# Pads made by GpSimd, a start put in another order, and rows of layer 2 loaded from inside layer 1

**Profile.** One profiled execution on the slowest core, in us unless ns is written; L12 is line 12 of the kernel. 1 busy time (PEld: TensorE's weight loads), 2 busy tenths in 40 slices (PEclk: granted clock), 3 DMA queues, 4 the chain that ended last, 5 costly groups with the idle time before them and its releaser, 6 DMA issues. The chain is left out here.

```text
span 1319.4 us, 30831 instructions
## 1 busy us (share of the span) xinstructions
PE 1200.7 (91%) x9780; PEld 967.4 (73%) x9780; DVE 838.8 (64%) x2809; ACT 491.8 (37%) x1155; POOL 443.2 (34%) x419
## 2 busy tenths in 40 slices
PE   4999999998799998999999899998899998999995
PEld 3677789986566665898787777776566665889994
DVE  5888734436677877443565588864567676755663
ACT  3655421113455655311111245544455654311110
POOL 1134632221224342733122156621134342522321
PEclk9999999997899999999999899998999999999998
DMA  9400345321312101367465200000123111355533
GB/s 272 153 18 35 103 139 158 127 78 58 131 57 75 42 35 46 110 206 232 147 204 162 82 17 1 1 1 25 57 81 98 34 42 42 97 114 146 147 59 88
DMA packets 89884, 122.72 MB, mean 93 GB/s; under 512 B 11329, under 2 KB 67009, under 8 KB 89473
## 3 DMA queue, kind: packets, MB, share of 16 engines
q1 hardware_dynamic: 50880, 57.50, 14.3%
q10 hardware_dynamic: 25632, 34.85, 7.9%
q0 software_dynamic: 13248, 28.81, 7.8%
HBM read 82.67 MB, written 40.56 MB: 93 GB/s over the span
## 5 line engine op out<-in xcount | busy, mean ns | idle before, releaser
L430 DVE TENSOR_REDUCE mha_nmax<-bank 128x2 f32<-128x512 f32 x256 | 170.2, 687 | 118.0 <-PE bank L579 94.4
L1692 PEld LDWEIGHTS bank<-f_xT,f_up 128*128 128x128 f32 x1840 | 217.6, 192 | 9.8 <-issue 5.1
L1692 PE MATMUL bank<-f_xT,f_up 128*128 128x128 f32 x1840 | 221.5, 276 | 0.9 <-DVE f_xT L1521 0.5
L320 ACT ACTIVATE l_took<-bank 128x512 f32<-128x512 f32 x256 | 139.0, 598 | 136.3 <-PE bank L587 136.3
L579 PE MATMUL bank<-l_took,mha_q 32*128 32x256 f32 x1024 | 148.7, 408 | 38.2 <-DVE mha_nmax L430 27.7
L1701 PE MATMUL bank<-f_down,f_hT 128*128 128x256 f32 x712 | 171.7, 382 | 4.2 <-DVE f_hT L1560 1.9
L579 PEld LDWEIGHTS bank<-l_took,mha_q 32*128 32x128 f32 x1024 | 91.3, 188 | 79.0 <-DVE mha_nmax L430 50.6
L587 PE MATMUL bank<-l_took 32*128 32x256 f32 x1024 | 145.2, 405 | 0.7 <-ACT l_took L320 0.7
L1701 PEld LDWEIGHTS bank<-f_down,f_hT 128*128 128x128 f32 x712 | 127.5, 190 | 22.4 <-DVE f_hT L1564 4.3
L1379 POOL DMA_INDIRECT yout<-f_y,f_to x56 | 69.0, 1232 | 185.2 <-DVE f_y L1600 80.6
L1442 ACT ACTIVATE f_hT<-bank,f_b 128x128 f32<-128x128 f32 x126 | 39.4, 363 | 223.0 <-PE bank L1692 223.0
(11 more groups left out here) (329 smaller groups left out, 2422.8 us busy)
## 6 DMA issues: line engine op xcount, KB each, us to landing
f_up<-in_W ACTq DMA_DIRECT2D x23, 512.0 KB, 4.6
l_took<-rows SPq DMA_DIRECT2D x76, 132.0 KB
f_down<-in_W ACTq DMA_DIRECT2D x18, 512.0 KB, 5.9
l_took<-rows SPq DMA_DIRECT2D x21, 264.0 KB
f_up<-in_W SPq DMA_DIRECT2D x9, 512.0 KB, 5.6
ring<-yout SPq DMA_DIRECT2D x8, 512.0 KB, 3.9
mha_ctxT<-in_ctxT SPq DMA_DIRECT2D x16, 256.0 KB, 2.9
f_down<-in_W SPq DMA_DIRECT2D x6, 512.0 KB, 6.9
```

Of the source, the lines that this page charges most:

```text
L320: act.activation(probT[:, n % SLOTS, :, :].rearrange("p c s -> p (c s)"), transposed_in(n)[:, :], ACT.Exp, scale=-1.0).then_inc(prob_ready, 1)
L430: vector.tensor_reduce(nmax[:, p, :, at], ps_s[n % 2][:, :].rearrange("p (k s) -> p k s", s=S), AX.X, ALU.min).then_inc(max_ready, 1)
L1692: ins = pe.matmul(into, up[q][i][:, c, m * P:(m + 1) * P], xT[:, c, :], start=c == 0, stop=c == DC - 1)
```

**Timings so far.**

- time, median of 3 (lowest, highest): 1319.08 us (1318.0, 1320.67)
- the profiled execution's own time: 1321.13 us
- its span in the trace: 1319.4 us
- busy TensorE matmul / weight load: 1200.7 / 967.4 us
- busy VectorE / ScalarE / GpSimd: 838.8 / 491.8 / 443.2 us
- mean granted TensorE clock: 0.978

**Reference program.**

```
x = x + attention_0(layernorm(x), ctx, mask)    # 4 query heads, one key/value head; rmsnorm gain (1 + scale)
x = x + experts_0(layernorm(x))                 # 8 experts, top 2
x = x + attention_1(layernorm(x), ctx)          # 16 heads of 16, 4 x 512 rows of 256
x = x + layernorm_affine(r + fused(r)), r = layernorm(x)   # 8 experts, top 2, the second sees the first's output
x = x + mlstm_2(layernorm(x), ctx, ctx)
x = x + mixing_2(layernorm(x))
x = x + attention_3(layernorm(x), ctx)          # 16 heads of 16
x = x + experts_3(layernorm(x))                 # 8 gated experts, top 2
```

**Patch.** In the 16-head attentions the pads are made by GpSimd, in its program's turn of batch 1, instead of by VectorE. In layer 0 VectorE normalizes the first batch ahead of the scaling of the weights, scales them in the order in which they are used, and counts them off one by one; TensorE runs 10 small matmuls ahead of the first transposes and 16 behind them, whose result nobody reads. The first three loads of layer 2 are issued at the end of layer 1's SyncE program, into the buffer that layer 1 had used for the rows of layer 0, and layers 0 to 2 share one outer scope, so that one clearing of semaphores with its barrier between layers 1 and 2 is gone.

```diff
@@ mha_block, gpsimd_program, loop over b
             if b >= 5:
                 rt.scatter(pool, b - 5)
+            if b == 1:
+                early.make_pads(pool)
@@ mha_block, vector_program, loop over u (b, s = divmod(u, 8))
-            if s == 3 and b == 1:
-                early.make_pads(vector)
@@ Early
-    def make_pads(self, vector):
+    def make_pads(self, eng):
         lo, _ = CONST["pads"]
         trash, none, beside = (self.G.consts[:, lo + k:lo + k + 1] for k in range(3))
-        self.lay_pads_in(vector)
-        vector.memset(self.rows[:, :, :], 0.0).then_inc(self.cleared, 1)
+        self.lay_pads_in(eng)
+        eng.memset(self.rows[:, :, :], 0.0).then_inc(self.cleared, 1)
...
@@ moe_block, sync_program
         if leaving:
             for b in range(2):
                 leaving.load(sync, b)
+        if fusing:
+            for b in range(FUSED_RING):
+                fusing.load_fused(sync, b)
@@ Handed
-    def __init__(self, nc, G, ctx, sems):
+    def __init__(self, nc, G, ctx):
...
+        self.fused = self.ring[:, :, :, :, :].rearrange("p b i k d -> p (b i k d)")[:, 0:FUSED_RING * TPB * D].rearrange(
+            "p (b k d) -> p b k d", k=TPB, d=D)
...
+    def load_fused(self, eng, b):
+        eng.dma_start(self.fused[:, b % FUSED_RING, :, :],
+                      self.yout[S * b:S * (b + 1), :].rearrange("(i p) d -> p i d", p=P)).then_inc(self.fused_in[b % FUSED_RING], 16)
@@
-def l0_and_l1(nc, G, a):
+def l0_to_l2(nc, G, a):
     with ExitStack() as ctx:
-        handed = Handed(nc, G, ctx, semaphores(nc, ctx, "l01_"))
+        handed = Handed(nc, G, ctx)
         l0(nc, G, a, handed)
         l1(nc, G, a, handed)
+        l2(nc, G, a, handed)
@@ l0_attention, vector_program
         moments_in(0)
+        normalize(0)
         vector.wait_ge(G.landed["att0"], 16 * 4)
         step(vector.tensor_scalar(gain[:, :], gain[:, :], 1.0, None, ALU.add))
-        for c in range(DC):
-            for part in (w[:, 0, c, :], wk[:, c, :], wv[:, c, :]):
-                ins = vector.tensor_scalar(part, part, gain[:, c:c + 1], None, ALU.mult)
-        ins.then_inc(scaled_w, 1)
-        normalize(0)
+        for part in (wk, w[:, 0], wv):
+            for c in range(DC):
+                ins = vector.tensor_scalar(part[:, c, :], part[:, c, :], gain[:, c:c + 1], None, ALU.mult)
+            ins.then_inc(scaled_w, 1)
@@ l0_attention, tensor_program
+        for _ in range(10):
+            pe.matmul(ps_s[0][:, 0:P], ident, ident, start=True, stop=True)
         turn(0)
+        for _ in range(16):
+            pe.matmul(ps_s[0][:, 0:P], ident, ident, start=True, stop=True)
         pe.wait_ge(scaled_w, 1)
         project_k(0)
+        pe.wait_ge(scaled_w, 2)
         project_q(0)
...
+        pe.wait_ge(scaled_w, 3)
         project_v(0)
@@ l2, sync
-                after(sync, z_added, b - RING + 1)
-                sync.dma_start(fused[:, b % RING, :, :], ...)
-            arrive(0)
+                sync.wait_ge(z_added, b - RING + 1)
+                handed.load_fused(sync, b)
...
-                if 0 < b < RING:
-                    arrive(b)
```

More of the change, by code:

```diff
@@ L1035, in bind @@
         self.ps_h = ((PS[7], PS[6]), (PS[2], PS[3])) if self.glu else ((PS[6],), (PS[7],))
-    def make_pads(self, vector):
+    def make_pads(self, eng):
         lo, _ = CONST["pads"]
         trash, none, beside = (self.G.consts[:, lo + k:lo + k + 1] for k in range(3))
-        self.lay_pads_in(vector)
-        vector.memset(self.rows[:, :, :], 0.0).then_inc(self.cleared, 1)
-        vector.wait_ge(self.cleared, 1)
+        self.lay_pads_in(eng)
+        eng.memset(self.rows[:, :, :], 0.0).then_inc(self.cleared, 1)
+        eng.wait_ge(self.cleared, 1)
         for k in range(self.T):
-            vector.tensor_scalar(self.rows[:, k, TOK:TOK + 1], trash, float(R * (9 + k)), None, ALU.add)
+            eng.tensor_scalar(self.rows[:, k, TOK:TOK + 1], trash, float(R * (9 + k)), None, ALU.add)
             if self.boost:
-                ins = vector.tensor_scalar(self.rows[:, k, TO:TO + 1], beside, float(2 * R * (2 + k)), None, ALU.add)
+                ins = eng.tensor_scalar(self.rows[:, k, TO:TO + 1], beside, float(2 * R * (2 + k)), None, ALU.add)
             else:
-                ins = vector.tensor_copy(self.rows[:, k, TO:TO + 1], none)
+                ins = eng.tensor_copy(self.rows[:, k, TO:TO + 1], none)
         ins.then_inc(self.pads_made, 1)
@@ L1219, in __init__, with moe_block @@
         self.marked, self.staged = s("marked"), s("staged")
-def moe_block(nc, G, ctx, sems, took, name, rt, early, weights, biases, affine=None, laid=None, leaving=None, first=False):
+def moe_block(nc, G, ctx, sems, took, name, rt, early, weights, biases, affine=None, laid=None, leaving=None, fusing=None, first=False):
     GLU, BOOST, SUMMED = biases is None, affine is not None, laid is not None
@@ L1449, in scalar_program, with lay_pads @@
             give(act, 1)
-    def lay_pads(vector):
+    def lay_pads(eng):
         lo, _ = CONST["pads"]
@@ L1456, in lay_pads @@
         for pad in tiles:
-            ins = vector.memset(pad[:, :], 0.0)
+            ins = eng.memset(pad[:, :], 0.0)
         ins.then_inc(zeroed, 1)
-        vector.wait_ge(zeroed, 1)
+        eng.wait_ge(zeroed, 1)
         for p in range(len(passes)):
             for k in range(2):
-                vector.tensor_scalar(pads[p][k][:, TOK:TOK + 1], trash, float(R * k), None, ALU.add)
+                eng.tensor_scalar(pads[p][k][:, TOK:TOK + 1], trash, float(R * k), None, ALU.add)
                 if BOOST and p == 0:
-                    ins = vector.tensor_scalar(pads[p][k][:, TO:TO + 1], beside, float(2 * R * k), None, ALU.add)
+                    ins = eng.tensor_scalar(pads[p][k][:, TO:TO + 1], beside, float(2 * R * k), None, ALU.add)
                 else:
-                    ins = vector.tensor_copy(pads[p][k][:, TO:TO + 1], none)
+                    ins = eng.tensor_copy(pads[p][k][:, TO:TO + 1], none)
     def vector_program(vector):
@@ L1717, in shared @@
     return sems, ctx.enter_context(nc.sbuf_tensor(name + "took", [P, NT, 2, D], F32))
+FUSED_RING = 3
 class Handed:
-    def __init__(self, nc, G, ctx, sems):
+    def __init__(self, nc, G, ctx):
         self.yout = G.yout
@@ L1726, in __init__ @@
         self.share = ctx.enter_context(nc.sbuf_tensor("ring_share", [P, 2, NT], F32))
-        self.landed = [sems(f"ring{r}_landed") for r in range(2)]
+        self.landed = [ctx.enter_context(nc.semaphore(f"ring{r}_landed")) for r in range(2)]
+        self.fused = self.ring[:, :, :, :, :].rearrange("p b i k d -> p (b i k d)")[:, 0:FUSED_RING * TPB * D].rearrange(
+            "p (b k d) -> p b k d", k=TPB, d=D)
+        self.fused_in = [ctx.enter_context(nc.semaphore(f"fused{r}_in")) for r in range(FUSED_RING)]
+    def load_fused(self, eng, b):
+        eng.dma_start(self.fused[:, b % FUSED_RING, :, :],
+                      self.yout[S * b:S * (b + 1), :].rearrange("(i p) d -> p i d", p=P)).then_inc(self.fused_in[b % FUSED_RING], 16)
     def load(self, eng, b):
@@ L1757, in l1 @@
         attend = mha_block(nc, G, ctx, sems, took, "mha1", a["ctxT"], rt, early, handed)
-        experts = moe_block(nc, G, ctx, sems, took, "f1_", rt, early, (a["W1_1"], a["W2_1"]), (a["b1_1"], a["b2_1"]), affine=a["affine1"])
+        experts = moe_block(nc, G, ctx, sems, took, "f1_", rt, early, (a["W1_1"], a["W2_1"]), (a["b1_1"], a["b2_1"]), affine=a["affine1"], fusing=handed)
         in_one_block(nc, G.PS, rt, attend, experts)
@@ L2247, in l0_attention, with l2 @@
     return Programs(sync_program, gpsimd_program, scalar_program, vector_program, tensor_program)
-def l2(nc, G, a):
+def l2(nc, G, a, handed):
     HEADS, DH = 4, 64
@@ L2259, in l2 @@
     LAG = 1
-    RING = 3
+    RING = FUSED_RING
     X, PS, name = G.X, G.PS, "l2_"
@@ L2266, in l2 @@
         ctxT = sb("ctxT", [P, B, DC, S])
-        fused, gamma = sb("fused", [P, RING, TPB, D]), sb("gamma", [P, D])
+        fused, gamma = handed.fused, sb("gamma", [P, D])
         z_stats, z_moments = sb("z_stats", [P, 2, TPB, 6]), sb("z_moments", [P, B, TPB, 2])
         z_var, z_rstd = sb("z_var", [P, B, TPB]), sb("z_rstd", [P, B, TPB])
-        fused_in, gamma_in = [sem(f"fused{r}_in") for r in range(RING)], sem("gamma_in")
+        fused_in, gamma_in = handed.fused_in, sem("gamma_in")
         z_ready, z_root, z_added = sem("z_ready"), sem("z_root"), sem("z_added")
@@ L2319, in arrive @@
             def arrive(b):
-                after(sync, z_added, b - RING + 1)
-                sync.dma_start(fused[:, b % RING, :, :], G.yout[S * b:S * (b + 1), :].rearrange("(i p) d -> p i d", p=P)).then_inc(fused_in[b % RING], 16)
-            arrive(0)
+                sync.wait_ge(z_added, b - RING + 1)
+                handed.load_fused(sync, b)
             sync.dma_start(gamma[:, :], a["affine1"][:, 0:D]).then_inc(gamma_in, 16)
@@ L3014 @@
 LAYERS = (
-    l0_and_l1,
-    l2,
+    l0_to_l2,
     l3,
```

**Forecast.** TensorE is busy for nine tenths of the span, so time is won only where it idles or runs slowly. Terms of 3.5, 6 and 2 us sum to 11.5, lowered to 10: 1309 us, range 1303 to 1315.

**Effect.** The edit hardly moved the run time (-0.4%).

The changed kernel takes 1311.89 us (median of 20 runs, 1308.0 to 1318.55) against 1317.59 us (20 runs, 1309.11 to 1321.11) for the kernel before, measured beside it. The ratio is 0.996, 95% interval 0.9946 to 0.9974: faster by about 5.3 us (0.004 x 1317.6), between 3.4 and 7.1 us. Each ratio in this document is estimated from all runs of the two kernels and is not the quotient of their medians, from which it differs by up to 0.002.

The account below looks back on a forecast made before the run.

Parts of the forecast that it names:

- the start: Layer 0: normalizing and transposing fall into the wait for weights, 26 spare matmuls raise the clock; 3.5 us off.
- the pads: Layers 1 and 3: without VectorE's pads, waits of 3.15 and 1.28 us and 2.5 us of slow matmuls go; 6 us off.
- the border: Between layers 1 and 2: the load leaves before the barriers and one barrier goes; 2 us off.
- the mask cast: Layer 0's start: ScalarE's mask copy holds the first projection to about 13 us.
- some of it will be taken back by waits behind: Whole kernel, no place named: later waits take back part of the 11.5 us, leaving 10.
- the statistics' wait of 2.17 us: Border of layers 1 and 2: the last 2.17 of 8 us before the fused rows' first statistics wait for the load.
- The way to the other side: GpSimd's slow pads delay normalization and stretch VectorE's extremes, spare matmuls delay the first projection: 1323 us; chance of slower 0.04.

Follow-up runs that it names:

- the start alone: The kernel before with only layer 0's new VectorE order and the spare matmuls: 1315.83 us, ratio 0.9959 (0.9931 to 0.9988).
- The border alone: The kernel before with only the three early loads of fused rows ending layer 1's SyncE program and one scope less: 1321.21 us, ratio 1.0003.

**Why the prediction was right in direction and range and too high in its sum.**

The forecast was 1309 us, 10 us off, in a range of 1303 to 1315; measured were 1311.89 us and a gain of 5.3 us (3.4 to 7.1), about half of it; of the distance to 1319.08 us, from which the forecast started, 1.5 us are that the kernel before took 1317.59 us in the runs beside the changed one. What the change did, by distances inside the traces of before and after: the start -3.25 us, the pads in layer 1 -5.93, in layer 3 -1.37, the end of layer 1's attention +3.51, the border +0.96. The sum is -6.1 us, and the timed gain agrees with it. Against the forecast's terms the border is off by 3.0 us, what was given back behind the pads by 2.0, the pads themselves by 1.3 the other way, the start by 0.3. The other 6.8 us between the two spans lie outside these distances; from 910 to 930 us, for one, the granted clock was 0.83 before, and 1.00 in the same part of the execution after.

**The main cause of the measured gain** is the pads' move off VectorE, worth 3.8 us net inside the traces, and beside it the new start, worth 3.25 us. With the pads' move alone the kernel took 1316.51 us against 1319.5, a ratio of 0.996 (0.9934 to 0.9986); with everything but it 1316.52 us against 1318.02, 0.9995 (0.9975 to 1.0016); with the start alone 1315.83 us against 1319.5, 0.9959 (0.9931 to 0.9988). The gains of the single parts add up to more than the whole, so the shares come from the traces and not from these times. In the trace TensorE's waits for VectorE's row extremes at the pads, 3.15 us in layer 1 and 1.28 us in layer 3, are gone.

**The start: 3.5 us forecast, 3.25 measured.** The forecast was that normalizing and transposing would fall into the wait for the weights, with the mask cast holding the first projection to about 13 us as the next limit. Both fell into that wait, and the first scores began at 20.69 us instead of 23.94. But the step behind the cast was wrong: the cast and the weights let the projection start at 13.0 us, and it started at 14.58, because TensorE was at the spare matmuls, put there to raise the clock, from 11.01 to 14.75. They did raise it (the first projection took 1.03 us instead of 2.05). Their delay cost nothing in this trace, where VectorE came to the result only at 17.13; in two others, in which the weights landed earlier (11.09 and 11.31 us), VectorE then waited 1.07 and 1.23 us for TensorE's projections. That the size came out so close is partly luck: over the traces the first scores stood at 23.84 to 24.78 us with the old start and at 19.95 to 20.69 with the new one. Of the 3.25 us 2.0 were left at the start of layer 1 in the profile after; 1.5 had gone at about 48 us in matmuls at the low clock, which traces with either start show.

**The pads: 6 us forecast, 7.3 in the two attentions, 3.8 net.** The forecast was the two waits and some 2.5 us of slow matmuls behind the first. The waits went, as forecast. The slow matmuls were read from one execution as if they belonged to the wait: with the pads put back on VectorE in the changed kernel, the same wait of 3.15 us was followed by two matmuls in 0.48 us instead of 0.80, and over the 8 us behind it the granted clock was 0.57 in two traces, 1.00 in one, and lowered for a part of the time in one. The term that was too small is the last one, "some of it will be taken back by waits behind", which allowed 1.5 us for the whole kernel. At the end of layer 1's attention alone 3.5 us came back. VectorE's pause there grew from 1.17 to 1.52 us in every trace in which the pad instructions had left VectorE's program, TensorE's wait with it from 1.65 to 2.00 us, and behind the longer wait the granted clock fell to 0.59 in the mean of 8 us. Three traces of three with the 2.00 us wait show it, none of four with 1.65 us; with spare matmuls in the wait the clock stayed at 1.00, the stretch from the attention's last reciprocals to the experts' first rows shrank from 31.18 to 28.89 us, and the kernel took 1309.51 us, a ratio of 0.9941. The Trainium skill, "TensorE: Matmul & The Clock Gate", section "HAM oscillation — how this bites in real kernels", tells how a wait between matmuls lets the clock drop, so that the matmuls behind it start cold; this case's traces agree, with 3.76 us for the 16 matmuls that take 2.03 us at the high clock. The waits of the page's example are longer, 3 to 5 us: here one of 2.00 us was followed by the low clock in three traces of three, and one of 3.15 us was not in one of four.

What stays open: why VectorE's pause grew. The profile names no releaser for it. And that the 0.35 us are what tips the clock rests on the count of traces and on the one trace with the wait filled, not on a run that lengthens the wait alone. In time, filling the wait gave some 2.5 us, with overlapping intervals.

**The border: 2 us forecast, a loss of 1 us measured.** This step failed: it was wrong in its sign, and is the largest miss of the sum. The forecast took the statistics' wait of 2.17 us for the end of the path. The statistics did start 1.2 us earlier behind the last scatter, but the centring then waited 1.31 us for gamma, and with gamma loaded early that wait went and the gate rows came no sooner (19.58 us behind the scatter, against 19.45). TensorE was what they hung on: it runs a fixed string of spare matmuls and centrings from the start of layer 2's block, and the block starts 5.65 us behind the scatter instead of 4.55. In every one of eight traces the gate rows came 13.4 to 14.1 us behind the block's start, and the start was late in all five with the early loads and in none of the three without. As the rows show it, SyncE issues the three loads for 1.41 us before it comes to the barrier; no run with only the number of loads ahead of the barrier changed was made. The border alone took 1321.21 us against 1319.5, a ratio of 1.0003 (0.9981 to 1.0025).

**The way to the other side** was that GpSimd's pads would be slow, stretch VectorE's work or hold up the next normalization, and that the spare matmuls would delay the first projection. The last came true, without a cost in the profile after: the spare matmuls held the first projection for some 1.5 us. The rest did not come: GpSimd was done with the pads about 30 us ahead of the place where VectorE had made them, though it took 7.6 us for them in layer 1 where VectorE took 4.7. It cleared the largest pad in 1.41 us, where VectorE took 1.38; its twelve instructions of 128x1 behind that took 0.21 us each and began about 0.27 us apart, VectorE's took 0.14 us and began 0.06 us apart. The Trainium skill, "GPSIMD Engine Reference", section "4.1 Engine selection", puts GpSimd at about VectorE's rate for operations with one input. The large clearing, which reads no input, runs at such a rate here; the small ones do not.

**What to carry to other kernels.**

Work taken off an engine inside a tight loop is worth the wait that it caused on the other engine, 3.15 and 1.28 us here, and not its own duration, 4.7 and 2.8 us. A low clock behind the wait can add to that, and what comes back further on takes from it, 3.5 us here. An early load is worth nothing until the engine that is last at that point has been found: here a fixed string of TensorE, started by a barrier, was last, and it began 1.1 us later when the loads were issued ahead of the barrier. Where TensorE's clock falls behind a wait, look for the wait in several traces and not in one, and try spare matmuls in it: they brought back 2.3 us here. They are free only as long as they end before the next operand is there. Seven of them took 3.19 us and held the transposes for some 0.9 us, and at the start 16 held the first projection for some 1.5 us; fewer were not tried.

**What the runs showed that was not expected.**

- Removing the pads' 25 instructions from VectorE's program in layer 1 lengthened a pause about 180 us behind them by 0.35 us, the same in four traces of four (1.52 us, against 1.17 in the four others).
- An execution's time moves with its mean granted clock: over the changed kernel's 20 runs from 0.982 and 1308 us to 0.974 and 1316 us. That spread is larger than any part of this change.
